# Coefficients expanded and the output product copied on ScalarE, the residual added on GpSimd, norm ahead of the skip term, a zero column in place of a cleared state

## The edit

Four edits, three of which move work between engines; no product on TensorE and no transfer changes its size or its place in its queue.

- `expand` moves from VectorE (between pairs `m` = 3 and 4) to ScalarE, behind the tanh. The norm is applied by an activation with a per-partition scale, the eight masked copies by eight more. ScalarE's second `scale_last` moves up, ahead of `square_and_high`.
- The output product is copied out of its bank by ScalarE into a new tile `oc` (`copy_out`, behind the taps of xrB), which frees the bank; GpSimd adds `oc` to `res` between its two convolutions, and the store waits for that sum. VectorE's `add_residual` goes.
- GpSimd's `norm` goes ahead of `skip_term`.
- `st[1]` is no longer cleared: in the first chunk of a set the four updates of the first token read a column of zeros, broadcast, in place of the old state. VectorE's program has these two pairs twice, behind branches on `k`. ("Spread as it was": TensorE's spreads are unchanged.)

```diff
             def store(T, j, c):
-                sp.wait_ge(*read_out(f"ou.{j}", c))
+                sp.wait_ge(out_added, T + 1)
                 sp.dma_start(out[T], res[:]).then_inc(stored, 16)
...
+            def expand(U):
+                act.wait_ge(th_done, U + 1)
+                act.wait_ge(nrm_done, U + 1)
+                nc.scalar.activation(q48[:, 0:DS], q48[:, 0:DS], ACT.Copy, scale=nrm[:]).then_inc(scaled_b, 1)
+                act.wait_ge(scaled_b, U + 1)
+                act.wait_ge(coef_done, U)
+                q3 = q48[:].rearrange("p (v d) -> p v d", v=3)
+                for b in range(NB):
+                    ins = nc.scalar.activation(x3[:, :, b * DS:(b + 1) * DS], q3, ACT.Copy, scale=msk[:, b:b + 1])
+                ins.then_inc(x3_done, 1)
+
+            def copy_out(T, j, c):
+                bank, before = bank_use(f"ou.{j}", c)
+                act.wait_ge(bank_ready[bank], before + 1)
+                act.wait_ge(out_added, T)
+                nc.scalar.activation(oc[:], wb[bank][:], ACT.Copy).then_inc(bank_free[bank], 1)
...
                         scale_taps(f"xrA.{j}", q, f, c)
+                        scale_last(q + 1, f)
                         square_and_high(U, 1 - j)
                         tanh_dt(U, j, c)
-                        scale_last(q + 1, f)
+                        expand(U)
                         scale_taps(f"xrB.{j}", q + 1, f, c)
+                        copy_out(T, j, c)
                         silu_gate(0, T, j, c)
...
+            def add_residual(T, j, c):
+                pool.wait_ge(*read_out(f"ou.{j}", c))
+                pool.wait_ge(res_loaded, 16 * (T + 1))
+                nc.gpsimd.tensor_tensor(res[:], oc[:], res[:], ALU.add).then_inc(out_added, 1)
...
                         affine(U, 1 - j)
+                        norm(U)
                         skip_term(U, 1 - j, j, c)
-                        norm(U)
                         low_part(U, 1 - j)
                         convolve(f"xrA.{j}", q, f, c)
+                        add_residual(T, j, c)
                         convolve(f"xrB.{j}", q + 1, f, c)
...
-            def update(T, i, p):
+            def update(T, i, p, first=False):
...
-                nc.vector._custom_dve(ADD_SAT, out=st[t % 2][:, g, :], in0=px[i % 2][:], in1=st[1 - t % 2][:, g, :],
+                before = zero[:].to_broadcast([P, DI]) if first else st[1 - t % 2][:, g, :]
+                nc.vector._custom_dve(ADD_SAT, out=st[t % 2][:, g, :], in0=px[i % 2][:], in1=before,
...
-                    with dve.If(k == 0):
-                        dve.wait_ge(y_done, 2 * TS * c + Y0)
-                        nc.vector.memset(st[1][:], 0.0).then_inc(state_zero, 1)
...
-                            update(T, 2 * m, j)
-                            update(T, 2 * m + 1, j)
+                            if j == 0 and m < 2:
+                                with dve.If(k == 0):
+                                    update(T, 2 * m, j, True)
+                                    update(T, 2 * m + 1, j, True)
+                                with dve.If(k != 0):
+                                    update(T, 2 * m, j)
+                                    update(T, 2 * m + 1, j)
+                            else:
+                                update(T, 2 * m, j)
+                                update(T, 2 * m + 1, j)
...
-                            if m == 3:
-                                expand(U)
...
                                 decays(U, 1 - j, j, c)
-                                add_residual(T, j, c)
```

More of the change, by code:

```diff
@@ L132, in build @@
         pcar = sb("pcar", [P, NG])
+        zero = sb("zero", [P, 1])
         pp = [sb(f"pp{p}", [P, NG, TS]) for p in range(2)]
@@ L144, in build @@
         res = sb("res", [P, DM])
+        oc = sb("oc", [P, DM])
         px = [psum(f"px{p}", [P, DI]) for p in range(2)]
@@ L189, in build @@
         x3_done = sem("x3_done")
+        scaled_b = sem("scaled_b")
+        out_added = sem("out_added")
         coef_step = sem("coef_step")
@@ L194, in build @@
         y_done = sem("y_done")
-        state_zero = sem("state_zero")
         decay_reset = sem("decay_reset")
@@ L648, in _ @@
             tanh_dt(0, 1, None)
+            expand(0)
             scale_last(1, 1)
@@ L683, in _ @@
             copy_yg(1, TILES)
+            copy_out(TILES, 0, CHUNKS)
         @block.gpsimd
@@ L790, in _ @@
                         affine(U, 1 - j)
+                        norm(U)
                         skip_term(U, 1 - j, j, c)
-                        norm(U)
                         low_part(U, 1 - j)
                         convolve(f"xrA.{j}", q, f, c)
+                        add_residual(T, j, c)
                         convolve(f"xrB.{j}", q + 1, f, c)
             apply_gate(TILES, 1, 1, CHUNKS - 1)
+            add_residual(TILES, 0, CHUNKS)
         @block.vector
@@ L806, in projections @@
                     .then_inc(x3_step, 1)
-                dve.wait_ge(x3_step, 2 * U + 1)
+                dve.wait_ge(x3_step, U + 1)
                 apart(dve)
@@ L811, in projections @@
                     .then_inc(bank_free[bank], 1)
[L813 to L823, removed]
             def decays(U, p, j, c):
@@ L898, in low_yg @@
                     .then_inc(yt_low, 1)
[L900 to L905, removed]
             dve.wait_ge(loaded, 16 * LOADS)
@@ L935, in _ @@
             nc.vector.memset(pcar[:], 1.0)
+            nc.vector.memset(zero[:], 0.0)
             nc.vector.memset(lhc[0][:], 0.0)
@@ L947, in _ @@
             projections(0, 1, None)
-            expand(0)
             decays(0, 0, 1, None)
@@ L954, in _ @@
                     c = s * CPS + k
-                    with dve.If(k == 0):
-                        dve.wait_ge(y_done, 2 * TS * c + Y0)
-                        nc.vector.memset(st[1][:], 0.0).then_inc(state_zero, 1)
-                        dve.wait_ge(state_zero, s + 1)
-                        apart(dve)
                     for j in range(TPC):
@@ L990, in _ @@
             low_yg(1, TILES)
-            add_residual(TILES, 0, CHUNKS)
 SETUP_V = 4
```

## The program it belongs to

```python
xr, gate = jnp.split(x @ W_in.T, 2, axis=-1)
xr = xr + t_emb[:, None, :]
xc = silu(causal_depthwise_conv4(xr, W_conv) + b_conv)
xn = layernorm(xc) * ln_g + ln_b
Bm, Cm, dt = jnp.split(xn @ W_xproj.T, 3, axis=-1)
dt = jnp.tanh(dt @ W_dt.T + b_dt) * 0.01
Ad = 1.0 + dt * -jnp.tanh(A_log)
Bd = Bm * jnp.minimum(jnp.linalg.norm(xn, axis=-1, keepdims=True), 1.0)
def step(h, inputs):                       # h starts at zero
    ad, bd, xt, ct = inputs
    h = jnp.clip(h * ad[:, :, None] + bd[:, :, None] * xt[:, None, :], -10.0, 10.0)
    return h, jnp.einsum('bd,bdh->bh', ct, h)
y = scan(step) + D * xn
out = x + (y * silu(gate)) @ W_out.T
```

## Where the time went without the edit

| | us |
|---|---|
| median of 3 runs | 5132.23 (5131.64 to 5132.78) |
| profiled execution, its own time | 5132.64 |
| its span, first to last instruction | 5130.8 |
| TensorE busy | 4937.1 (96%) |
| TensorE's weight loads busy | 2777.6 (54%) |
| VectorE busy | 3929.3 (77%) |
| GpSimd busy | 3037.9 (59%) |
| ScalarE busy | 2509.4 (49%) |

### One profiled run, no edit

The page is one execution under the profiler, slowest core; times in us unless marked ns, Lnnn a source line. Parts: engine busy times, 40 slices in busy tenths (PEclk is TensorE's granted clock), DMA queues, the critical chain, the costliest instruction groups (busy, mean ns, idle before and its releaser), DMA issues. The chain is left out here.

```text
span 5130.8 us, 90613 instructions
## 1 busy us (share of the span) xinstructions
PE 4937.1 (96%) x26735; PEld 2777.6 (54%) x26735; DVE 3929.3 (77%) x6206; ACT 2509.4 (49%) x6186; POOL 3037.9 (59%) x2610
## 2 busy tenths in 40 slices
PE   5999999999999999999999999999999999999998
PEld 4555555555555555555555555555555555555555
DVE  3877777777777778777777777777777777777776
ACT  4445545545454454455445545544544454454454
POOL 4656655655566566566555655665665566556555
PEclk7999999999999999999999999999999999999999
DMA  2221121121112212211211122122121211211221
GB/s 93 72 74 59 67 74 63 67 71 66 64 63 71 71 59 72 73 59 68 73 62 66 63 71 70 63 71 71 60 70 62 73 63 64 75 65 63 72 69 60
DMA packets 192028, 348.26 MB, mean 68 GB/s; under 512 B 33280, under 2 KB 100352, under 8 KB 191760
## 3 DMA queue, kind: packets, MB, share of 16 engines
q1 hardware_dynamic: 192016, 348.12, 19.3%
HBM read 111.27 MB, written 33.82 MB: 28 GB/s over the span
## 5 line engine op out<-in xcount | busy, mean ns | idle before, releaser
L886 DVE CUSTOM_DVE_ANT_0 st<-px,st,lim 128x1024 f32<-128x1024 f32 x2048 | 2653.8, 1337 | 837.2 <-issue 744.2
L378 PE MATMUL wb<-win,xg 128*128 128x512 f32 x2048 | 968.5, 605 | 85.2 <-DVE res L904 85.2
L345 PE MATMUL wb<-xt,win 128*128 128x256 f32 x4192 | 1005.0, 388 | 10.9 <-ACT later L571 10.4
L702 POOL TENSOR_TENSOR tap<-tap,later 128x512 f32<-128x512 f32 x786 | 964.7, 1227 | 48.4 <-ACT later L571 7.2
L425 PE MATMUL py<-st,lhc 128*32 128x512 f32 x8208 | 986.9, 598 | 1.3 <-DVE yt_lo L897 0.8
L711 POOL TENSOR_TENSOR nmean<-sums 128x1 f32<-128x1 f32 x129 | 24.9, 193 | 1537.6 <-ACT xn L583 1537.6
L345 PEld LDWEIGHTS wb<-xt,win 128*128 128x128 f32 x4192 | 775.1, 192 | 150.6 <-issue 47.5
L411 PE MATMUL px<-stack,cf 32*128 32x512 f32 x4096 | 753.2, 444 | 26.7 <-DVE st L886 26.7
L605 ACT ACTIVATE sg<-wb 128x512 f32<-128x512 f32 x256 | 152.8, 597 | 1085.5 <-PE wb L378 1084.7
L378 PEld LDWEIGHTS wb<-win,xg 128*128 128x128 f32 x2048 | 358.0, 190 | 554.5 <-issue 413.4
L571 ACT ACTIVATE later<-wb,wc 128x256 f32<-128x256 f32 x1572 | 651.6, 510 | 0.0
(11 more groups left out here) (96 smaller groups left out, 5780.1 us busy)
## 6 DMA issues: line engine op xcount, KB each, us to landing
stack<-xhi SPq DMA_DIRECT2D x1032, 128.0 KB, 2.0
stack<-xn SPq DMA_DIRECT2D x516, 128.0 KB, 2.0
xt<-in_xT SPq DMA_DIRECT2D x66, 512.0 KB, 3.8
xg<-in_xT SPq DMA_DIRECT2D x129, 256.0 KB, 3.0
res<-in_xtok SPq DMA_DIRECT2D x129, 256.0 KB, 2.5
out<-res SPq DMA_DIRECT2D x129, 256.0 KB, 2.2
win<-in_w_in SPq DMA_DIRECT2D x1, 4096.0 KB, 12.6
st<-in_w_out SPq DMA_DIRECT2D x1, 2048.0 KB, 18.0
```

The costliest lines, as they stand in the source:

```text
L345: mm = nc.tensor.matmul(wb[bank][:, part * CH:(part + 1) * CH], win[:, kd, blk * P:(blk + 1) * P], xt[:, kd, :], start=(kd == 0), stop=(kd ...
L378: mm = nc.tensor.matmul(wb[bank][:], src[:, kd, :], win[:, kd, DI + h * HALF:DI + (h + 1) * HALF], start=(kd == 0), stop=(kd == KD - 1))
L702: nc.gpsimd.tensor_tensor(acc, acc, later[q % 2][tap - 1][:, :, :, 0:n].rearrange("p k n x -> p (k n) x"), ALU.add)\
L886: nc.vector._custom_dve(ADD_SAT, out=st[t % 2][:, g, :], in0=px[i % 2][:], in1=st[1 - t % 2][:, g, :], s0=lim[p][:, 0, col:col + 1], s1=li ...
```

## On the chip

Faster: a run takes 2.4% less time than it did.

The changed kernel takes **5007.94 us** (median of 4 runs, 5005.89 to 5008.44) against 5132.05 of before on the same chip (5131.64 to 5132.78, 4 runs): a ratio of 0.9757, 95% interval 0.9740 to 0.9774, 124 us less. The forecast was 5021, with a range of 5006 to 5062. The profiled execution took 5008.12 us, its span 5006.3.

The account below looks back on a forecast made before the run. TensorE, busy nearly always, was taken as the bound, its main hole the gate waiting for VectorE's residual add. Savings 70.4 + 42.4 - 1.2 = 111.6 us from 5132.64 gave 5021 us, range 5006 to 5062.

Parts of the forecast that it names:

- The gate's term: First gate product on TensorE, freed by ScalarE copying the output product: 0.55 us less a tile, 128 x 0.55 = 70.4 us.
- forecast rest of 0.1 us of stall: Before the first gate product on TensorE: some 0.1 us of stall stays, against an undisturbed start at 1144.55.
- Worth nothing alone: VectorE losing the expansion (2.10 us and eight small multiplies) gains nothing alone; the updates it frees were done in time.
- Norm was costed: GpSimd's norm ahead of the skip term: ends 1.2 us sooner, skip term and low part 1.3 later; put at 0.
- no other row of TensorE is late: In a steady tile on TensorE, only the gate product after the spread at 1143.88 is late, 1.34 us instead of 0.67.
- The expansion stayed hidden: Nine ScalarE instructions between tanh and taps of xrB, 0.26 each, 2.4 us: costed at 0, 1.1 us a tile at worst.
- The rival that ScalarE becomes the bound: Dearer expansion steps make TensorE wait for the coefficients' bank: 5034 to 5072, 9%; slower, up to 5162, 3%.
- The zero column's 42.4: At four set starts, without the memset's wait, the crossing falls to a plain period: 10.6 us each, 42.4 us less.
- The end, 1.2: At the run's end, the last add becomes a copy and a slower sum: 0.60 + 1.28 - 0.69 = 1.2 us more.
- Limits against GpSimd: Rival: GpSimd's last sum holds VectorE's limits' multiply, delaying wd's transpose and TensorE; 0.5 us error costs 40 us, 5061; 12%.

## Review

### Why the prediction was right, and where not

The two large terms were right in place and nearly in size, and nothing that was put at 0 cost much. The time lies within the range, but only 2 us above its lower end, and below the 5010 to 5034 that were given 70% (the terms named for that range add up to 5013 to 5032). Without the 7 us that nobody foresaw it would have been 5015.

- **The gate's term, 70.4: right in place, small in size.** It is 0.585 x 128 = 75, just past the upper end of the bounds of 0.51 to 0.58, which stood for a start 0.04 to 0.11 us behind TensorE; the copy starts after 0.04, as the silu of the same form does in the earlier trace rows. The forecast rest of 0.1 us of stall is there.
- **"Worth nothing alone": wrong.** The step failed on its reason: "the updates that it frees were done in time for the spread". That looks at the updates. But the same prediction had said a paragraph above that VectorE's add comes behind the decays, these behind two updates, and these behind the expansion. Freed of the multiply's wait, the add is in time and brings 0.39 a tile. That the forecast did not suffer is luck: the copy takes the same gain, so that beside it the moves bring 0 as said, or rather -6.
- **Norm was costed for what it frees on GpSimd and ScalarE only.** That, taken alone, it ends VectorE's multiply 1.14 us sooner (5.83 us ahead of that spread instead of 4.69, medians), 55 us for two exchanged lines, was in the earlier trace rows side by side (the low part's end at 1139.14, the multiply's at 1139.19), and was used for a rival alone.
- **That "no other row of TensorE is late" in a plain tile: wrong.** The transpose of `wd` comes 0.91 us behind its spread in the kernel before (1152.42 to 1153.33), against 0.66 undisturbed, in every tile. The change leaves that as it is. Three VectorE instructions moved behind `wd` win 36 us, half as much as the gate's term.
- **The expansion stayed hidden behind TensorE's product.** Nine steps were forecast at 2.4 us, by 0.26 each; they take 2.26 (1070.95 to 1073.21), after a norm that is 0.16 us ahead of them. The rival that ScalarE becomes the bound didn't come, and its room was larger than read.
- **The zero column's 42.4: right.** 42.2 in the trace (three times 10.7 and 10.2), 41.0 alone.
- **The end, 1.2: right, but hidden.** From the last product's end to the end of the run it is 1.24 longer (4.46 instead of 3.22). The last tile's transposes and product ahead of it happen to be 1.0 shorter: after TensorE has stood for GpSimd, its granted clock is 0.50 in the product's first 5.3 us in the kernel before and in its first 4.0 us in the changed one, and 0.98 and 1.00 after that; the product's steps are 0.43 us in the one part and 0.23 in the other. In the fourteen traces that product takes 7.6 to 8.5 us, whatever the edit, so this 1.0 is luck.
- **Limits against GpSimd: a tie, and luck.** The limits start 7.00 us behind the gate, as counted; GpSimd's last sum ends 7.12 behind it, not 6.95, so it is still under way. In plain tiles that costs 0.01 us, in eight tiles 0.6; 0.57 us more on GpSimd costs 62. The rival's mechanism is real; its price was wrong in form, since a later end of GpSimd does not go "straight into" TensorE without limit: here the one instruction under way is waited for, 1.1 to 1.3 us at most, and a still later GpSimd (the sum of 128x512) costs less again.
- **Not foreseen: 7 us from four bytes.** 258.2 to 255.6 ns for 22 steps a tile.

The terms as measured: 75.0 for the gate, 7.0 for the steps, 42.2 for the crossings and 0.6 in the late tiles and the last, less 0.2 at the end, are 124.6, the difference of the spans. The 13 us by which the forecast was high are 4.6 of the gate, 7 of the steps and 1 of TensorE's clock in the last tile.

### What to carry to other kernels

An engine that works through its queue in order is late for everything behind the delay: follow the queue to the last instruction that someone waits for before calling freed time worthless. Gains that end one and the same wait don't add up; run each part alone, and the cheapest (here two exchanged lines, or one copy) may hold most or all of it. Where a small operation waits for another engine's instruction, move it behind what others wait for instead of counting on tenths.

### What the runs showed of the hardware

- The multiply of 16 columns on VectorE takes 0.16 to 0.17 us alone. Where a GpSimd instruction on SBUF is under way, it ends 0.03 to 0.04 us behind that one's end, each time in fourteen traces, and takes up to 2.28. Between two GpSimd instructions, 0.08 us apart, it gets through: an extra sum of 128x512 cost 11 us, one of half that size 62.
- A matmul's step can hang on where tiles lie in SBUF: 2 to 2.6 ns of 258, from a shift by four bytes a partition. It is 255.5 to 256.0 in nine kernels that have that tile and 257.9 to 258.3 in four that don't (in the tenth, with norm late, TensorE's wait falls into the product). Of the product's operands `yt_hi` and `yt_lo` are shifted; other tiles in use then, the state among them, are shifted with them, so what in SBUF does it stays open.
- VectorE's add starts 0.13 us behind the product that it waited for, ScalarE's copy 0.04. In VectorE's program a second wait, for the loaded residual, stands behind the first, and the trace has a register instruction between them; whether the other order saves the 0.09 us wasn't tried.
